# Whole 128-column products in place of four 32-column strips: projections, second expert products of layer 0, first expert products of layer 1

## The chip, the cores and the metric

The kernel runs on one Trainium2 chip, on all eight of its cores. Each core runs the same program on its own data: two cores share one of the four sequences, both compute the first layer for all 512 tokens of it, and each finishes 256 tokens in the second layer. The cores do not talk to each other. The metric is the device time in microseconds of the slowest core; a run's time is a little longer than the span of that core in the profile, which goes from its first to its last instruction.

## What is computed

Two transformer layers over `x` of shape (4, 512, 128). Cut to what matters here (16 heads of 8 columns, 8 experts, 2 of them used per token):

```python
xn = layernorm(x)
# layer 0: plain causal attention, plus a block of its own on the same xn
x = x + causal_attention(xn) + block(xn)
#   block: h = ln(xn); q = h @ Wq + bq; k = h @ Wk + bk; causal attention; a = o @ Wo + bo + xn
#          h2 = ln(a); gate = softmax over the top 2 of h2 @ Wr + br
#          mid = gelu(h2 @ e_w1[e] + e_b1[e])        # 128 -> 512, for each of 8 experts
#          eo  = mid @ e_w2[e] + e_b2[e]             # 512 -> 128
#          result = sum over e of gate[e] * eo[e], plus a
xn = layernorm(x)
# layer 1: attention without a mask, plus a second expert layer
x = x + attention(xn) + moe(xn)
#   moe: h = sum over the token's experts of gelu(xn @ w_in[e] + b_in[e]); y = h @ w_out[e] + b_out[e]; weighted sum
```

All inputs and the output are float32.

## The kernel before

Everything of one sequence stays on the chip. Tokens lie in four tiles of 128. There is one program for each engine, and all of them walk through the same list of steps, `order.plan`, which is spelled out by hand in the string `SCORE`: a letter takes the next step of a chain (M the row maxima of an attention, S its scores, V its products with the values, E and O the first and second products of layer 0's experts, I and J those of layer 1, F the normalization, routing and projections between the layers, H the ends of an attention), and a digit gives the step's PSUM bank. No step is placed by a planner, so the order of the work is the same before and after the change. Engines wait for each other by counting semaphores; a step waits for the step that last used its bank.

On TensorE the products have three shapes, by how much of the 128 x 128 array the kept operand (the one loaded as weights) fills:

- strips, 128 rows by 32 columns: the helper `columns` cuts a kept operand of 128 columns into four pieces of 32 and issues one matmul for each, into 32 PSUM partitions each. Its matmuls have line L1010. Nearly every float32 product goes this way, and the values step has strips of its own (L1152).
- half the rows, 64 by 128: scores and maxima of the attentions, in pairs (L1101, L1105, L1131); the bias product of the gates (L1224) has 48 rows.
- whole, 128 by 128: the first expert products of layer 0 (`split_product`, L1015 to L1017, three products of rounded parts), the transposes (`turn`, L1057) and the matmuls on zeros that `keep_warm` issues (L1024).

A float32 matmul of the program stands in the trace as two weight loads and two matmuls, one pair after the other ("pass" below); the program has 512 strips of second expert products and the trace 1024 records of them. A `split_product` matmul is one record each.

The second expert products of layer 0 (step `expert_out`, layer 0, tile `expert_w_out`): for each expert and each half of the tokens, 2 tiles of 128 tokens x 4 pieces of the 512 middle columns, summed in one bank: 8 products of 128 x 128 by 128. There are 16 such steps, so 128 products. VectorE multiplies each result by its gate and adds it to `acc` (L836).

Of the kernel before, what the change touches and what calls it, by code (L numbers as in the profile page):

```python
# [12 lines left out]
P = 128  # L13
TILES = 4
HEADS, HD = 16, 8

QUADS, QH = 4, 4
# [10 lines left out]
OWN_TILES = TILES // 2  # L28
# [255 lines left out]
def build(nc, x, own, proj_in, proj, w_expert_in, w_expert_out, w_in, w_out, routers, cols, row, expert_bias, out):  # L284
# [3 lines left out]
    with ctx:  # L288
# [698 lines left out]
        def _(eng):  # L987
# [19 lines left out]
            def columns(dst, kept, moving, start=True, stop=True):  # L1007
                for c in range(COLUMN_TILES):
                    some = slice(COLUMN * c, COLUMN * c + COLUMN)
                    ins = eng.matmul(dst[some, :], kept[:, some], moving, start=start, stop=stop)  # L1010
                return ins


            def split_product(dst, kept, moving, first=True, last=True):
                eng.matmul(dst, kept[:, 0], moving[:, 0], start=first, stop=False)  # L1015
                eng.matmul(dst, kept[:, 0], moving[:, 1], start=False, stop=False)  # L1016
                return eng.matmul(dst, kept[:, 1], moving[:, 0], start=False, stop=last)  # L1017
# [23 lines left out]
            for step in order.plan:  # L1041
# [18 lines left out]
                elif kind == "project":  # L1060
# [8 lines left out]
                    dst = bank(step)  # L1069
                    if u == 2 and k == 0:  # L1070
                        eng.wait_ge(vector_done.sem, order.dve["own_T"])
                        ins = columns(dst[:, 0:OWN_TILES * P], proj_qk[:, u, k, :], own_T[:, :])
                    elif k < 2:
                        ins = columns(dst, proj_qk[:, u, k, :], src[:, :])
                    else:
                        for t in range(TILES):
                            ins = columns(dst[:, t * P:(t + 1) * P], src[:, t * P:(t + 1) * P], projs[:, VALUES_OF[u], :])
# [118 lines left out]
                elif kind == "route":  # L1196

                    layer = step[2]
                    src = (normed_T["a"], own_T)[layer]
                    eng.wait_ge(vector_done.sem, order.dve["own_T"] if layer else order.dve["turn", b, "a"])  # L1200
                    dst = bank(step)
                    for t in range(TILES_OF[layer]):
                        ins = columns(dst[:, t * EXPERTS:(t + 1) * EXPERTS], src[:, t * P:(t + 1) * P], router[:, layer, :])
                    ins.then_inc(work_full.sem, 1)
                    work_full.count()
                elif kind == "route_turn":

                    eng.wait_ge(gate_split.sem, 4 * (order.gates.index(step[1:]) + 1))
                    dst = bank(step)
                    parts = gate_part_of[step[2]][:, :, :, :].rearrange("p t n e -> p t (n e)")  # L1210
                    for t in range(TILES_OF[step[2]]):
                        for some in (slice(0, COLUMN), slice(COLUMN, GATE_ROWS)):
                            ins = eng.matmul(dst[some, t * P:(t + 1) * P], parts[:, t, some], ident16[:, :],
                                             start=True, stop=True)
                    ins.then_inc(work_full.sem, 1)
                    work_full.count()
                elif kind == "route_bias":

                    eng.wait_ge(vector_done.sem, order.dve["route_turn", b, step[2]])
                    if b == 0:  # L1220
                        eng.wait_ge(bias_landed.sem, 16 * len(BIAS_PARTS))
                    dst = bank(step)
                    for t in range(TILES_OF[step[2]]):
                        ins = eng.matmul(dst[:, t * P:(t + 1) * P], gateT_of[step[2]][:, t * P:(t + 1) * P],  # L1224
                                         bias_stack[:, step[2], :], start=True, stop=True)
                    ins.then_inc(work_full.sem, 1)
                    work_full.count()
                elif kind == "expert_in":

                    layer, e, k = step[2:]  # L1230
                    if layer == 0 and k == 0:
                        eng.wait_ge(gpsimd_done.sem, order.pool["weight_split", 0, e])
                    if layer == 1 and (e, k) == (0, 0):
                        eng.wait_ge(last_loaded.sem, 16 * LAST_PIECES)
                    eng.wait_ge(vector_done.sem, order.dve["own_T"] if layer else order.dve["a_parts"])
                    dst = pair(step)
                    for f in range(2):
                        if layer:
                            ins = columns(dst[:, f, 0:OWN_TILES * P], win[:, QH * e + 2 * k + f, :], own_T[:, :])
                        else:  # L1240
                            ins = split_product(dst[:, f, :], w_parts[:, e % WEIGHT_SLOTS, :, 2 * k + f, :], a_parts[:, :, :])
                    ins.then_inc(pair_full.sem, 1)
                    assert pair_full.count() == order.pair[step] + 1
                elif kind == "expert_out" and step[2] == 0:
                    e, k = step[3:]
                    eng.wait_ge(outs_loaded[e].sem, 16)
                    eng.wait_ge(probs_ready.sem, order.pair["expert_in", b, 0, e, 1] + 1)
                    dst = bank(step)
                    middle = probs[:, order.slot["expert_in", b, 0, e]]
                    for n, t in enumerate(range(TILES // OUT_HALVES * k, TILES // OUT_HALVES * (k + 1))):  # L1250
                        for f in range(QH):
                            ins = columns(dst[:, n * P:(n + 1) * P], middle[:, f, t * P:(t + 1) * P], expert_w_out[:, e, f, :],
                                          start=f == n == 0, stop=(n, f) == (TILES // OUT_HALVES - 1, QH - 1))
                    ins.then_inc(values_done.sem, 1)
                    assert values_done.count() == order.done[step]
                elif kind == "expert_out":
                    layer, e, k = step[2:]
                    if k == 0:
                        eng.wait_ge(probs_ready.sem, order.pair["expert_in", b, layer, e, 1] + 1)
                    dst = bank(step)  # L1260
                    middle = probs[:, order.slot["expert_in", b, layer, e]]
                    for t in range(OWN_TILES):
                        some = slice(t * P, (t + 1) * P)
                        ins = columns(dst[:, some], middle[:, k, some], wout[:, QH * e + k, :])
                    ins.then_inc(values_done.sem, 1)
                    assert values_done.count() == order.done[step]
# [312 lines left out]
```

## Time and profile before

| | before |
|---|---|
| median of 3 runs | 191.19 us (189.99 to 192.07) |
| profiled execution | 191.14 us |
| span of its slowest core (core 4) | 189.4 us |
| TensorE busy, share of the span | 173.5 us, 92% |
| VectorE, ScalarE, GpSimd | 121.2, 119.9, 65.7 us |

The profiled execution's own time is 191.14 us, 1.7 us over the span of the slowest core. The other cores lie between 184.7 and 189.3 us. In the profile PE stands for a matmul and PEld for a weight load of TensorE, DVE for VectorE, ACT for ScalarE, POOL for GpSimd. A form such as "128\*32 128x128 f32" is the kept operand's rows and columns, then the moving operand's rows and columns. Matmuls overlap, so the durations of single ones add up to more than the time they take together.

### The profile page before, as it was taken

To read this page: it belongs to the slowest core of one execution; us is meant where nothing else is said; L and a number is where in the kernel's file an instruction comes from. 1 tells how busy PE (TensorE), PEld (TensorE's weight loads), DVE (VectorE), ACT (ScalarE), POOL (GpSimd) and SP (SyncE) were. 2 spreads that over 40 slices of the span, in tenths; PEclk is the share of its full clock that TensorE was granted. 3 is DMA by queue.
4 is the path that set the end of the run, shared out by engine and by line. 5 is a ranking of instruction groups with operands and counts; after the bars stand their busy time and mean duration, and the time that the engine had idled before them with its cause. 6 is when DMAs were issued, how large, how long until landed. Compare 5 with 4: busy or idle time off the path is not lost.

```text
span 189.4 us, 6969 instructions; the slowest of 8 cores (184.7 to 189.4 us)
## 1 busy us (share of the span) xinstructions
PE 173.5 (92%) x2981; PEld 105.1 (56%) x2991; DVE 121.2 (64%) x257; ACT 119.9 (63%) x152; POOL 65.7 (35%) x150
## 2 busy tenths in 40 slices
PE   7789978499999999999999999999999997999993
PEld 2245424244346455477888688889964533333562
DVE  3589899758999696938312231015455999998362
ACT  4983848245668877999397959950000938647850
POOL 5643484553346656521122470200002226112100
PEclk9999999859999999999999999999999999999999
DMA  3889753832131420571000000200000350000001
GB/s 70 105 260 227 141 148 88 186 100 57 48 134 50 132 66 10 170 235 50 13 28 3 3 3 35 83 3 3 7 0 0 101 151 12 3 7 9 10 5 31
DMA packets 12656, 13.22 MB, mean 70 GB/s; under 512 B 3656, under 2 KB 9600, under 8 KB 12560
## 3 DMA queue, kind: packets, MB, share of 16 engines
q1 hardware_dynamic: 11472, 11.84, 24.3%
q10 hardware_dynamic: 1152, 0.92, 2.1%
q8 instruction: 24, 0.39, 0.9%
q14 instruction: 8, 0.07, 0.2%
HBM read 6.93 MB, written 0.16 MB: 37 GB/s over the span
## 4 chain that ended last, share of the span: by engine, by line
PE 61%; DVE 22%; DMA 5%; ACT 4%; issue 4%; ACTq 2%; POOL 1%; SPq 0%; DVEq 0%
PE psum L1010 23%; DVE neg_max L641 15%; PE psum L1152 11%; PE psum L1131 6%; PE psum L1101 4%; PE psum L1015 4%; PE psum L1017 4%; PE psum L1016 4%; DMA q_stack<-maxT 3%; PE psum L1024 3%; ACTq L445 2%; ACT v_ones L886 2%; DMA x_in<-x 1%; PE psum L1057 1%; ACT probs L940 1%
## 5 line engine op out<-in xcount | busy, mean ns | idle before, releaser
L641 DVE TENSOR_REDUCE neg_max<-psum 128x2 f32<-128x1024 f32 (+2 forms) x64 | 66.8, 1086 | 9.5 <-PE psum L1105 9.1
L940 ACT ACTIVATE probs<-psum 128x1024 f32<-128x1024 f32 (+1 forms) x64 | 56.4, 918 | 22.7 <-PE psum L1131 22.3
L1152 PE MATMUL psum<-probs,v_ones 128*32 128x256 f32 (+3 forms) x384 | 32.6, 434 | 0.0
L836 DVE SCALAR_TENSOR_TENSOR acc<-psum,gate,acc 128x128 f32<-128x128 f32 x32 | 9.8, 347 | 31.7 <-PE psum L1010 31.5
L1360 POOL TENSOR_SCALAR_AFFINE_SELECT probs<-probs 128x512 f32<-128x512 f32 x32 | 20.2, 640 | 27.0 <-ACT probs L940 26.9
L1010 PE MATMUL psum<-expert_w_out,probs 128*32 128x128 f32 x1024 | 29.2, 273 | 0.0
L1010 PEld LDWEIGHTS psum<-expert_w_out,probs 128*32 128x32 f32 x1024 | 27.7, 110 | 1.2 <-issue 1.0
L1131 PE MATMUL psum<-q_stack,k_stack 64*128 64x256 bf16 (+3 forms) x192 | 21.6, 298 | 6.0 <-DMA q_stack<-maxT 4.0
L980 ACT ACTIVATE probs<-psum,col 128x512 f32<-128x512 f32 (+1 forms) x40 | 23.0, 646 | 3.9 <-PE psum L1017 3.6
L1101 PE MATMUL psum<-k_stack,q_stack 64*128 64x512 bf16 (+3 forms) x136 | 20.2, 327 | 2.5 <-ACT probs L940 0.9
L1131 PEld LDWEIGHTS psum<-q_stack,k_stack 64*128 64x128 bf16 x192 | 7.1, 94 | 18.9 <-DMA q_stack<-maxT 6.4
L876 ACT ACT_TABLE_LOAD x12 | 15.4, 1283 | 3.1 <-issue 2.9
L1324 POOL TENSOR_TENSOR w_parts<-raw_in,w_parts 128x512 fp32r<-128x512 f32 x8 | 10.2, 1278 | 15.9 <-ACT w_parts L962 15.9
L1105 PEld LDWEIGHTS psum<-above,pick 64*128 64x128 bf16 x256 | 11.9, 99 | 5.5 <-issue 2.1
L1101 PEld LDWEIGHTS psum<-k_stack,q_stack 64*128 64x128 bf16 x136 | 7.0, 96 | 13.7 <-issue 5.3
L1152 PEld LDWEIGHTS psum<-probs,v_ones 128*32 128x32 f32 x384 | 9.5, 110 | 7.3 <-issue 3.7
L1105 PE MATMUL psum<-above,pick 64*128 64x64 bf16 x256 | 13.6, 195 | 0.0
L909 ACT ACTIVATE heads_raw<-psum 128x512 f32<-128x512 f32 x1 | 0.6, 597 | 20.5 <-PE psum L1010 20.5
L1015 PE MATMUL psum<-a_parts,w_parts 128*128 128x512 f32 x32 | 13.0, 405 | 0.0
L1016 PE MATMUL psum<-a_parts,w_parts 128*128 128x512 f32 x32 | 12.5, 391 | 0.0
L1017 PE MATMUL psum<-a_parts,w_parts 128*128 128x512 f32 x32 | 12.5, 391 | 0.0
L1024 PE MATMUL psum<-zeros 128*128 128x512 bf16 (+1 forms) x44 | 11.2, 358 | 0.8 <-issue 0.8
(157 smaller groups left out, 214.2 us busy)
## 6 DMA issues: line engine op xcount, KB each, us to landing
raw_in<-w_expert_in SPq DMA_DIRECT2D x8, 256.0 KB, 3.6
expert_w_out<-w_expert_out SPq DMA_DIRECT2D x8, 256.0 KB, 3.5
k_stack<-part SPq DMA_DIRECT2D x14, 128.0 KB, 2.9
q_stack<-part SPq DMA_DIRECT2D x10, 128.0 KB, 3.1
projs<-proj SPq DMA_DIRECT2D x1, 512.0 KB
q_stack<-k_stack SPq DMA_DIRECT2D x4, 128.0 KB, 4.4
k_stack<-part ACTq DMA_DIRECT2D x4, 128.0 KB, 3.6
win<-w_in SPq DMA_DIRECT2D x2, 256.0 KB, 3.6
```

The lines of the kernel that those rows point to most:

```text
L641: eng.tensor_reduce(neg_max[:, q % 2, :, xs[0]:xs[-1] + 1, i], src, AX_X, ALU.max, negate=True).then_inc(vector_done.sem, 1)
L940: eng.activation(dst, src, ACT.Exp, scale=SCALE).then_inc(probs_ready.sem, 1)
L980: ins = eng.activation(probs[:, order.slot[step[:-1]], 2 * k + f, some], two_banks(step)[:, f, some], ACT.Gelu_apprx_tanh if layer else AC ...
L1010: ins = eng.matmul(dst[some, :], kept[:, some], moving, start=start, stop=stop)
L1015: eng.matmul(dst, kept[:, 0], moving[:, 0], start=first, stop=False)
L1016: eng.matmul(dst, kept[:, 0], moving[:, 1], start=False, stop=False)
L1017: return eng.matmul(dst, kept[:, 1], moving[:, 0], start=False, stop=last)
L1101: ins = eng.matmul(dst[:, a, col0:col0 + keys], queries[:, i * P:(i + 1) * P], seen, start=True, stop=not CAUSAL[u])
L1105: ins = eng.matmul(dst[:, a, col0:col0 + HALF], pick[rows_of, upper, :], above[rows_of, upper, :], start=False, stop=upper == 1)
L1131: ins = eng.matmul(dst[:, a, n * width:(n + 1) * width], k_stack[slot][rows_of, head, j * P:(j + 1) * P], q_stack[slot][rows_of, head, que ...
L1152: ins = eng.matmul(sum_bank[COLUMN * c:COLUMN * c + V_COLS, q0:q1], v_ones[u][:, j, g // 2 * QH + c, col0:col0 + V_COLS], probs[:, order.s ...
L1360: eng.affine_select(out=diagonal, in_=diagonal, compare_op=ALU.is_ge, fill=no_chance, base=0, pattern=[[0, QH], [1, P]], channel_multiplie ...
```

## The change

A new helper `product` issues one matmul with all 128 columns of the kept operand. Three places use it, or the same thing written out: the query and key projections (`project` with k below 2), the first expert products of the last layer (`expert_in`, layer 1), and the second expert products of layer 0. All else that went through `columns` (the value projections, the turns and spreads, the output projections, the routing, the second expert products of layer 1) stays in strips.

```diff
+            def product(dst, kept, moving):
+                return eng.matmul(dst, kept, moving, start=True, stop=True)
+
...
-                        ins = columns(dst[:, 0:OWN_TILES * P], proj_qk[:, u, k, :], own_T[:, :])
+                        ins = product(dst[:, 0:OWN_TILES * P], proj_qk[:, u, k, :], own_T[:, :])
                     elif k < 2:
-                        ins = columns(dst, proj_qk[:, u, k, :], src[:, :])
+                        ins = product(dst, proj_qk[:, u, k, :], src[:, :])
...
-                            ins = columns(dst[:, f, 0:OWN_TILES * P], win[:, QH * e + 2 * k + f, :], own_T[:, :])
+                            ins = product(dst[:, f, 0:OWN_TILES * P], win[:, QH * e + 2 * k + f, :], own_T[:, :])
...
-                            ins = columns(dst[:, n * P:(n + 1) * P], middle[:, f, t * P:(t + 1) * P], expert_w_out[:, e, f, :],
-                                          start=f == n == 0, stop=(n, f) == (TILES // OUT_HALVES - 1, QH - 1))
+                            ins = eng.matmul(dst[:, n * P:(n + 1) * P], middle[:, f, t * P:(t + 1) * P],
+                                             expert_w_out[:, e, f, :], start=f == n == 0,
+                                             stop=(n, f) == (TILES // OUT_HALVES - 1, QH - 1))
```

The order of steps is untouched on every engine; VectorE and ScalarE issue the same instructions. On TensorE four matmuls become one. Two places show it, with the tiles named as out<-in and the kept and moving columns after them.

TensorE in the middle of the expert stage: a run of second expert products (`expert_w_out`) stands between the gates' bias product and two values steps (`v_ones`). Before:

```order
L1131 MATMUL psum<-q_stack,k_stack 128x256 x4
L1131 MATMUL psum<-q_stack,k_stack 128x128 x4
L1224 MATMUL psum<-bias_stack,gateT 128x128 x4
L1010 MATMUL psum<-expert_w_out,probs 32x128 x64
L1152 MATMUL psum<-probs,v_ones 32x256 x4
```

Changed:

```order
L1135 MATMUL psum<-q_stack,k_stack 128x256 x4
L1135 MATMUL psum<-q_stack,k_stack 128x128 x4
L1228 MATMUL psum<-bias_stack,gateT 128x128 x4
L1256 MATMUL psum<-expert_w_out,probs 128x128 x16
L1156 MATMUL psum<-probs,v_ones 32x256 x4
```

The run of 64 strips is 16 whole products, in the same place; the values behind it are strips as before, so the array's shape now changes between the two rows where it did not.

TensorE at the end of the expert stage: first expert products (`a_parts`, whole), the long run of second ones, the output projection of an attention (`projs`, strips) in the middle of it, then the matmuls on zeros, the transposes, and the projections and first expert products of layer 1 (`proj_qk`, `win`). Before:

```order
L1017 MATMUL psum<-a_parts,w_parts 128x512
L1010 MATMUL psum<-expert_w_out,probs 32x128 x192
L1010 MATMUL psum<-projs,headsT 32x128 x16
L1010 MATMUL psum<-expert_w_out,probs 32x128 x64
L1024 MATMUL psum<-zeros 128x512 x19
L1057 MATMUL psum<-ident,normed_h 128x128 x4
L1024 MATMUL psum<-zeros 128x512 x3
L1010 MATMUL psum<-normed_T_h,proj_qk 32x512 x4
L1010 MATMUL psum<-own_T,proj_qk 32x256 x4
L1010 MATMUL psum<-own_T,win 32x256 x8
```

Changed:

```order
L1021 MATMUL psum<-a_parts,w_parts 128x512
L1256 MATMUL psum<-expert_w_out,probs 128x128 x48
L1010 MATMUL psum<-projs,headsT 32x128 x16
L1256 MATMUL psum<-expert_w_out,probs 128x128 x16
L1028 MATMUL psum<-zeros 128x512 x19
L1061 MATMUL psum<-ident,normed_h 128x128 x4
L1028 MATMUL psum<-zeros 128x512 x3
L1015 MATMUL psum<-normed_T_h,proj_qk 128x512
L1015 MATMUL psum<-own_T,proj_qk 128x256
L1015 MATMUL psum<-own_T,win 128x256 x2
```

The first and the second expert products are now both whole, and the output projection stands alone as strips between whole products.

## Rows read from the trace of the kernel before

**Rows 1.** The page's first part: busy us (share of span) and instructions, each engine.

```profile
PE 173.5 (92%) x2981; PEld 105.1 (56%) x2991; DVE 121.2 (64%) x257; ACT 119.9 (63%) x152; POOL 65.7 (35%) x150
```

**Rows 2.** Busy time by stretch; after the engines TensorE's granted clock, DMA share, GB/s.

```profile
core 4: us, PE busy (x) PEld busy (x) DVE busy (x) ACT busy (x) POOL busy (x), PEclk, DMA share, GB/s
80.00:139.60 59.60, 59.60 (x1274) 49.64 (x1264) 18.98 (x53) 38.83 (x55) 12.57 (x20) 1.00 0.12 37
```

**Rows 3.** Waits from 80 to 139.6: who waited, for whom, total us, times, longest.

```profile
DVE acc L836 <- PE psum L1010: 30.4, 13, 8.8
```

**Rows 4.** Chain that ended last, 80 to 140.5 us: start, us until next piece, what.

```profile
96.31 5.38 PE psum L1010 x192
...
102.12 0.43 PE psum L1015
102.55 0.24 PE psum L1016
...
109.36 3.63 PE psum L1010 x128
112.99 0.65 PE psum L1152 x16
113.64 0.43 PE psum L1015
114.07 0.23 PE psum L1016
...
124.75 14.98 PE psum L1010 x544
```

**Rows 5.** Groups by form: count | busy us, mean ns of one; second experts, projections, first experts.

```profile
L1010 PE MATMUL psum<-expert_w_out,probs 128*32 128x128 f32 x1024 | 29.2, 273 | 0.0
L1010 PEld LDWEIGHTS psum<-expert_w_out,probs 128*32 128x32 f32 x1024 | 27.7, 110 | 1.2 <-issue 1.0
L1010 PE MATMUL psum<-normed_T_h,proj_qk 128*32 128x512 f32 x24 | 3.0, 598 | 1.2 <-DVE normed_T_h L546 1.0 <-issue 0.2
L1101 PEld LDWEIGHTS psum<-heads_raw,heads_inv 64*128 64x128 f32 x24 | 2.0, 186 | 2.0 <-POOL above L1277 1.0 <-issue 0.4 <-DVE neg_max L641 0.3
L1016 PEld LDWEIGHTS psum<-a_parts,w_parts 128*128 128x128 f32 x32 | 6.0, 188 | 1.1
```

**Rows 6.** Timeline of PE at four transposes and at the zeros' matmuls: start, us, what, count.

```profile
77.94 0.66 PE L1057 MATMUL psum<-ident,normed_h 128*128 128x128 f32 x4
139.89 4.05 PE L1024 MATMUL psum<-zeros 128*128 128x512 bf16 x18 [0.16 <-issue]
```

**Rows 7.** Those four transposes alone: duration ns min/median/max, first and last start.

```profile
L1057 PEld LDWEIGHTS psum<-ident,normed_h x4: 138/140/143, 77.9 to 78.2; 128*128 128x128 f32 x4
L1057 PE MATMUL psum<-ident,normed_h x4: 272/272/328, 77.9 to 78.3; 128*128 128x128 f32 x4
```

**Rows 8.** Zeros' matmuls by form, as in rows 5.

```profile
L1024 PE MATMUL psum<-zeros 128*128 128x512 bf16 x34 | 9.2, 381 | 0.8 <-issue 0.8
```

**Rows 9.** Chain again, around the projections and the first products of layer 1.

```profile
9.02 1.10 PE psum L1010 x8
10.15 0.76 DVE head_sums L573
...
27.62 1.04 PE psum L1010 x8
28.68 0.61 ACT part L911
...
145.40 1.10 PE psum L1010 x8
...
146.52 0.61 ACT heads_raw L909
...
156.17 1.17 PE psum L1010 x20
...
157.37 0.04 DVE maxT L652
```

## The prediction

> **What bounds the kernel now.** I read the page's busy times first, then a table by stretch, the waits, the chain that ended last, and last the groups by form for durations. TensorE is busy for 92% of the span [rows 1], which alone says little, since matmuls overlap. The table by stretch says where it decides: from 80 to 139.6 us, the expert stage of layer 0, it is busy for all of 59.60 us at a granted clock of 1.00, while VectorE is busy for 18.98 and ScalarE for 38.83 us [rows 2]. In that stretch VectorE waits 30.4 us for the second expert products [rows 3]; no wait of a TensorE matmul is listed there. The chain is TensorE's own work from end to end [rows 4]. So a microsecond more or less there moves the end by a microsecond. All 128 second expert products of layer 0 lie in it. Of the other changed products, only those that stand on the chain count, at four places [rows 9]; elsewhere TensorE comes early and waits for VectorE.
>
> **Part 1: the second expert products, a pass.** A strip product is four strips side by side, in two passes. Two runs on the chain give pace and entry: 192 records (48 sets of four) take 5.38 us and 544 records (136 sets, with the output projection's eight) take 14.98 [rows 4], so a set takes (14.98 - 5.38) / 88 = 0.1091 us, and 5.38 - 48 x 0.1091 = 0.14 is left for changing into strips. The run of 128 agrees: 3.63 - 32 x 0.1091 = 0.14. A product is thus 0.218 us in strips.
>
> A whole product streams the same 128 columns in each of two passes, 256 passes in all, with a load of 128 columns before each. The trace has no such pass, so I bound it. From below: 128 to 512 moving columns add 598 - 273 = 325 ns, 0.85 ns a column, so 128 columns stream in 0.108 us. The load: 128 columns in place of 32 add 186 - 110 = 76 ns, 0.79 ns a column, 0.101 us for 128 (all [rows 5]). So a load fits under a stream, with almost nothing to spare, if it may run under it at all. The nearest row is the transposes, whole and float32, 128 columns, a load each: four in 0.66 us, of which the first record is 0.328, so (0.66 - 0.328) / 3 = 0.111 [rows 6, 7]; the last digit of 0.66 makes this 0.109 to 0.112. I take 0.110, between it and the strips: 256 x (0.110 - 0.1091) = +0.2 us. The low end is 256 x (0.108 - 0.1091) = -0.3.
>
> The high end comes from the first expert products, whole and with a load as long (188 ns [rows 5]): the 47 after the first one of the last run take from 114.07 to 124.75, 0.2272 us each [rows 4]. The zeros' matmuls, as wide and whole but with bfloat16, go at (4.05 - 0.381) / 17 = 0.2158 [rows 6, 8]. If those 0.0114 us are the price of a long load, it is 256 x 0.0114 = +2.9 us here. I take the transposes since their moving operand is plain float32 at 128 columns, as here.
>
> Does the load hide? The first expert products say yes: 0.2158 plus a load of 0.101 in a row would be 0.317, and they take 0.227 [rows 4 to 6]. The Trainium skill, TensorE: Matmul & The Clock Gate, Part 3 (packing small matmuls), says that a weight load overlaps matmuls in flight only where its row group differs. A whole product fills all row groups each time, so by that rule no load would hide here and the time would be that of rival C; the trace disagrees at 0.227 against 0.317, though no row shows it for 128 moving columns of plain float32 in the whole array.
>
> **Part 2: changes of shape.** Entering strips costs 0.14 us, from half rows or from whole. Entering a whole product costs more, since its first load is longer: 0.43 - 0.24 = 0.19 after half rows and 0.43 - 0.23 = 0.20 after strips [rows 4]; I use 0.20. Between products of one shape nothing shows. Entering half rows is as dear from either, so it drops out. The 128 products lie in six runs:
> 1. Scores before, values (strips) behind: +0.06 in, +0.14 out.
> 2. Scores before, scores behind: +0.06.
> 3. First experts before, values behind: -0.14 in, +0.14 out.
> 4. Bias product before, values behind: +0.06, +0.14.
> 5. First experts before, output projection (strips) behind: -0.14, +0.14.
> 6. Output projection before, zeros behind: +0.20. What leaves the run is fill, as the next real work waits for VectorE's normalization of the sums.
>
> Sum: 0.20 + 0.06 + 0 + 0.20 + 0 + 0.20 = +0.66 us. VectorE's 32 gate products have the waits of [rows 3] as cover: they only come later. ScalarE, busy for 38.83 of 59.60 us, is free for what reaches it later.
>
> **Part 3: projections and layer 1.** Passes stream as many columns as before, with loads far shorter than the streams. What is new is the first load out of a wait, 0.101 against 0.025 us by the 0.79 ns a column: +0.08 at 9.02, at 145.40 and at 156.17, and +0.06 at 27.62, which follows maxima. Behind each, another engine stands on the chain (VectorE at 10.15 and 157.37, ScalarE at 28.68 and 146.52 [rows 9]) and passes it on. The products at 156.17 are followed by the turn of the maxima in strips, for which VectorE waits: +0.14. Sum +0.44 us. The value projection, routing and later strips of layer 1 also change shape once more, but TensorE waits for VectorE behind them; if that cover were gone, each would cost 0.14.
>
> **Sum.** +0.2 + 0.66 + 0.44 = +1.3 us on the profiled execution's 191.14 (span 189.4, 1.7 around it): 192.5 us, +0.7%. The median of the three runs, 191.19, is as good as the same.
>
> **Rivals.**
> A, the forecast: loads hide, shapes cost. From 191.5 (low pass, part 3 covered) to 193.3 (pass of 0.112).
> B, slower, one mechanism: a long load costs something in every pass, as the first expert products' 0.0114 us may show. +2.9 + 1.1 = 195.1 us. For it: the same load, in the whole array. Against: the transposes, which would then take 0.120 and not 0.111; but their load is the shorter one, 140 ns a record [rows 7] where 128 columns otherwise take 186, so they don't settle it. The point where it decides: 1% is 1.91 us, less 1.10 for parts 2 and 3, over 256 passes: a pass of 0.1123 us and more makes it slower.
> C, no load hides: 256 x 0.101 + 1.1 = +27, 218 us. Against it stands the 0.227 of part 1.
> D, no loss: 768 fewer matmuls and as many fewer loads relieve TensorE's issue, and the shape changes are partly pulled under other work: -0.3 to 0, 190.8 to 191.1 us. Against it: a set of strips takes 0.109, and its stream alone 0.108, so issue costs no more than a hundredth now; and the 0.14 and 0.20 stand openly on the chain.
>
> **How the numbers follow.** A 0.72, B 0.13, C 0.05, D 0.10. The time is A's, 192.5. The range reaches to B at the top and a little under D at the bottom, 190.6 to 195.3, and leaves out C and the tails. About 1%, 189.3 to 193.1 us, is what a measurement of this kernel can tell from no change, by the spread of the three runs. A lies inside but near the edge: 0.10 of its 0.72 I count as slower. So slower 0.28 (B, C, that part), same 0.69, faster 0.03, for which no row holds the 1.9 us that it needs.
>
> **What would show it.** Pass pace: run 2, now 48 records, should take 48 x 0.110 + 0.20 = 5.5 us against 5.38; with B 6.0, with C 10.3. Shapes: the first expert product behind a values step should still show 0.43 on the chain, and so should no second expert product behind a first one; values behind second products should show 0.14 extra where they showed none. The stretch from 80 to the last second expert product should grow by 0.9 us, with the clock still at 1.00. The forecast is wrong if that stretch shrinks, if a pass is over 0.112, or if the time moves outside it.

## The result, and the profile after

The changed kernel takes 191.63 us (median; 190.75 to 193.92) against 190.47 (189.24 to 194.62) for the one before, measured beside each other: a ratio of 1.0094, 95% interval 1.0071 to 1.0117, so about +1.8 us of 190.5 by the ratio, with +1.35 to +2.2 as its bounds. It is taken over the runs in the faster of the two states that either kernel shows, and so is not the quotient of the two medians (1.0061). 192.5 and +0.7% had been forecast.

Single executions differ by more than the change: the two that were profiled took 190.80 us (changed) and 191.14 (before). One reason stands in the profiles. On four cores of before and on two of the changed kernel the granted clock is 0.50 (1.2 GHz, the lower of TensorE's two levels) for a stretch that begins 9.5 to 10.7 us after the start. The first projections take 3.1 to 3.7 us on these cores and 1.9 to 2.0 on the others, and what follows comes later. In 21 of the changed kernel's 22 executions the slowest core has a mean clock below 0.994. So stages are compared below, and not spans. Numbers by core are taken, here and in the experiments, from cores that show the full granted clock in the stretch spoken of.

Part 1 of the changed kernel's page answers [rows 1]. Below it, from part 3, stands the queue that carries the engines' instructions: packets, MB, share of 16 DMA engines.

```profile
PE 176.9 (94%) x2139; PEld 107.8 (57%) x2139; DVE 120.9 (64%) x257; ACT 119.9 (63%) x152; POOL 65.8 (35%) x150
...
q8 instruction: 17, 0.28, 0.6%
```

TensorE has 1,694 records fewer (2981 + 2991 before) and is busy for 3.4 us longer. The second line had no part in the forecast; the page of before has `q8 instruction: 24, 0.39, 0.9%` there. It will matter.

The expert stage as a stretch, from the first of the first expert products to the end of the last second one, and below it the wait that answers [rows 3]:

```profile
core 0: us, PE busy (x) PEld busy (x) DVE busy (x) ACT busy (x) POOL busy (x), PEclk, DMA share, GB/s
79.81:139.87 60.06, 60.06 (x495) 50.97 (x496) 18.02 (x52) 37.87 (x54) 12.02 (x20) 1.00 0.12 35
```

```profile
DVE acc L836 <- PE psum L1256: 31.2, 14, 8.7
```

TensorE is still busy for all of it, at the full clock, and VectorE still waits. Before, the same stretch went from 80.92 to 139.73, 58.81 us, so the change costs 1.25 us here. The chain of waits through it, core 0 (start, us until the next piece, what):

```profile
86.43 3.77 PE psum L1256 x32
90.19 0.36 PE psum L1156 x8
...
90.61 0.43 PE psum L1019
...
95.45 5.55 PE psum L1256 x48
...
104.16 0.23 PE psum L1021
104.39 1.79 PE psum L1256 x16
106.18 1.00 PE psum L1156 x8
...
108.69 3.77 PE psum L1256 x32
112.46 0.79 PE psum L1156 x16
...
124.37 10.72 PE psum L1256 x96
135.09 1.01 PE psum L1010 x32
136.10 3.77 PE psum L1256 x32
```

Two numbers come out of these rows. **A pass:** two runs stand directly behind first expert products, which are whole as well (the 0.23 at 104.16 is the last of one such run), so no shape changes: 10.72 / 96 = 0.1117 us, and 1.79 / 16 = 0.112. **Entering whole products from half rows:** 5.55 - 48 x 0.1117 = 0.19, and 3.77 - 32 x 0.1117 = 0.20. Before, the values step behind the first run took 0.22 (start 91.17 there), and the one behind the fourth 0.65 [rows 4]; now 0.36 and 0.79, 0.14 more each. The first expert product behind it still shows 0.43. So 256 x (0.1117 - 0.1091) = +0.67 us is the pass, and the remaining 0.58 are the shapes.

The groups by form, to be read beside [rows 5] (count | busy us, mean ns | idle before):

```profile
L1256 PE MATMUL psum<-expert_w_out,probs 128*128 128x128 f32 x256 | 30.0, 277 | 0.0
L1256 PEld LDWEIGHTS psum<-expert_w_out,probs 128*128 128x128 f32 x256 | 29.2, 192 | 0.8 <-issue 0.5
```

A load of 128 columns shows 192 ns where one of 32 showed 110, and yet a pass of 0.112 us comes out: most of the load lies under the matmul ahead of it.

The end of layer 1 gets shorter. From the end of the expert stage to the end of the span all eight cores now take 49.11 to 49.17 us; before, they took 49.38 to 50.41, 49.89 in the mean. On the chain of before, core 4, the last transfer of turned maxima stands for 2.24 us:

```profile
175.47 0.30 DVE maxT L652
...
175.79 2.24 DMA q_stack<-maxT
...
178.08 0.61 PE psum L1131 x8
```

On the chain of the changed kernel, core 0, TensorE goes through the same place on its own work and the transfer is not there:

```profile
174.22 1.00 PE psum L1156 x16
175.22 0.49 PE psum L1010 x20
```

In the front the opposite happened on core 1. The chain at the second transfer of turned maxima of the first attention, first before, then after:

```profile
33.62 0.20 DVE maxT L652
33.81 2.27 DVE neg_max L641 x3
```

```profile
31.65 1.78 SPq L445
...
33.48 0.57 SPq L1444
...
34.09 3.02 DMA q_stack<-maxT
```

Before, VectorE's maxima were the chain there. After, one issue of a `k_stack` transfer on SP takes 1.78 us in place of some 0.6, the 256 KB load behind it (L1444, `raw_in<-w_expert_in`) is issued 0.61 us ahead of the small transfer where it had been 1.76, and the transfer takes 3.02 us and holds the chain. This pair of cores is a clear case, not the whole picture: that transfer was late on four of the eight cores of before too (2.4 to 4.3 us), and on seven of the eight after. How much the front loses is taken from all profiles, further down.

### The profile page after: what moved, and what is told of

Same layout as the page of the kernel before. It is cut to its first block, busy times and chain, and to the rows that moved or that the text cites. A ratio compares the mean times of both kernels' runs of the same rounds, so it can differ in the third digit from the quotient of the medians.

```text
span 189.0 us, 5275 instructions; the slowest of 8 cores (186.7 to 189.0 us)
## 1 busy us (share of the span) xinstructions
PE 176.9 (94%) x2139; PEld 107.8 (57%) x2139; DVE 120.9 (64%) x257; ACT 119.9 (63%) x152; POOL 65.8 (35%) x150
## 4 chain that ended last, share of the span: by engine, by line
PE 75%; DVE 12%; DMA 3%; ACT 3%; issue 3%; SPq 2%; POOL 1%; DVEq 0%; ACTq 0%
PE psum L1256 16%; PE psum L1156 12%; PE psum L1105 9%; DVE neg_max L641 8%; PE psum L1010 6%; PE psum L1135 6%; PE psum L1015 6%; PE psum L1028 5%; PE psum L1019 4%; PE psum L1021 4%; PE psum L1020 4%; ACT probs L940 2%; PE psum L1061 2%; DMA x_in<-x 2%; SPq L445 2%
## 5 line engine op out<-in xcount | busy, mean ns | idle before, releaser
L1156 PE MATMUL psum<-probs,v_ones 128*32 128x256 f32 (+3 forms) x384 | 31.5, 422 | 0.0
L1256 PE MATMUL psum<-expert_w_out,probs 128*128 128x128 f32 x256 | 30.0, 277 | 0.0
L1256 PEld LDWEIGHTS psum<-expert_w_out,probs 128*128 128x128 f32 x256 | 29.2, 192 | 0.8 <-issue 0.5
L1135 PE MATMUL psum<-q_stack,k_stack 64*128 64x256 bf16 (+3 forms) x192 | 21.1, 291 | 3.2 <-DMA q_stack<-maxT 2.7
L1105 PE MATMUL psum<-k_stack,q_stack 64*128 64x512 bf16 (+3 forms) x136 | 19.4, 315 | 2.4 <-ACT probs L940 1.0
L1028 PE MATMUL psum<-zeros 128*128 128x512 bf16 (+1 forms) x54 | 14.2, 363 | 0.0
L1109 PE MATMUL psum<-above,pick 64*128 64x64 bf16 x256 | 13.1, 189 | 0.0
```

The costliest lines, as they stand in the source:

```text
L1028: eng.matmul(sum_bank[:, 0:sum_cols], zeros[:, 0:P], zeros[:, 0:sum_cols], start=not open_sum, stop=not open_sum)
L1105: ins = eng.matmul(dst[:, a, col0:col0 + keys], queries[:, i * P:(i + 1) * P], seen, start=True, stop=not CAUSAL[u])
L1109: ins = eng.matmul(dst[:, a, col0:col0 + HALF], pick[rows_of, upper, :], above[rows_of, upper, :], start=False, stop=upper == 1)
L1135: ins = eng.matmul(dst[:, a, n * width:(n + 1) * width], k_stack[slot][rows_of, head, j * P:(j + 1) * P], q_stack[slot][rows_of, head, que ...
L1156: ins = eng.matmul(sum_bank[COLUMN * c:COLUMN * c + V_COLS, q0:q1], v_ones[u][:, j, g // 2 * QH + c, col0:col0 + V_COLS], probs[:, order.s ...
L1256: ins = eng.matmul(dst[:, n * P:(n + 1) * P], middle[:, f, t * P:(t + 1) * P], expert_w_out[:, e, f, :], start=f == n == 0, stop=(n, f) == ...
```

## The experiments

The reasons to be tested: the expert stage (pass and shapes, theory 1, against the rivals that the expectations name), the front (theory 3), and, once the instruction packets had been seen, their place in time (theory 4). Theory 2, that the loss lies in the other edits, is the rival of the first two runs. "Stretch" is the expert stage by its records, 0.07 longer than on the chain: 58.88 us before, 60.13 after, on all eight cores. "Tail" is the rest of the span behind it. "First values to heads" is the front's stretch from the first product with values to the first matmul on `head_sums`.

**Second expert products alone.** Against before:

```diff
-                            ins = columns(dst[:, n * P:(n + 1) * P], middle[:, f, t * P:(t + 1) * P], expert_w_out[:, e, f, :],
...
+                            ins = eng.matmul(dst[:, n * P:(n + 1) * P], middle[:, f, t * P:(t + 1) * P],
+                                             expert_w_out[:, e, f, :], start=f == n == 0,
...
```

> Only the second expert products of layer 0 are whole; projections and layer 1's first expert products stay in strips. By the expert stretch I mean, on the chain of waits, from the first first-expert product to the end of the last second-expert product: 58.81 us before, 60.06 in the changed kernel. Theory 1 (a whole pass takes 0.1117 us where a set of strips takes 0.1091, +0.66 over 256 passes, and changes of shape cost +0.6): the stretch is 60.06 again, and the time is 1.2 to 1.5 us over the kernel before, since what layer 1 gains in the changed kernel is missing here. Theory 2 (the loss sits in the other edits, at the projections and in layer 1): the stretch stays at 58.8 and the time at that of before.

Measured: stretch 60.13 to 60.15 on all cores; the front's two projections of `normed_T_x`, from the first matmul of one to the end of the other, 9.01 us on six cores as before (9.2 on two); tail 49.35 to 50.27 as before. The ratio is 1.0038 (0.9996 to 1.0080), which by itself does not exclude zero. The mean span of all cores with a mean clock of 0.997 and more is less scattered than the slowest core: 187.84 us in these executions against 186.68 in those of before that ran beside them, +1.16. The whole +1.25 of the stretch belongs to these products, and neither the front nor the tail does.

**All of the rest of the change.** The other edits (projections and layer 1's first expert products), without this one.

```diff
-                        ins = columns(dst, proj_qk[:, u, k, :], src[:, :])
+                        ins = product(dst, proj_qk[:, u, k, :], src[:, :])
...
-                            ins = columns(dst[:, f, 0:OWN_TILES * P], win[:, QH * e + 2 * k + f, :], own_T[:, :])
+                            ins = product(dst[:, f, 0:OWN_TILES * P], win[:, QH * e + 2 * k + f, :], own_T[:, :])
...
```

> The reverse: projections and layer 1's first expert products are whole, the second expert products stay in strips. Theory 1: the expert stretch is 58.81 as before; behind it the work of layer 1 is 0.2 to 0.3 us shorter, since three steps and the matmuls on zeros between them now have one shape, while the two projections ahead cost 0.1: time within 0.3 us of before, rather below. The prediction's part 3 would have +0.44 us. Theory 2: the time of the changed kernel, +1.2 us.

Measured: stretch 58.88 to 59.35 (three cores at 58.9; the others paused for a few tenths in the strips, for which I have no cause), projections of the front 9.11 against 9.01, tail 49.12 to 49.24 on all eight, and the front's second transfer late on seven of eight. Ratio 0.9986 (0.9947 to 1.0025); mean span of the cores with a clock of 0.997 and more 186.39 against 186.68. What these edits add in the front they get back in the tail.

**Whole only behind first expert products** (56 of the 128).

```diff
...
+                            if (e, k) in ((2, 1), (4, 0), (4, 1), (5, 0), (5, 1), (6, 0), (6, 1)):
+                                ins = eng.matmul(dst[:, n * P:(n + 1) * P], middle[:, f, t * P:(t + 1) * P],
+                                                 expert_w_out[:, e, f, :], start=f == n == 0,
+                                                 stop=(n, f) == (TILES // OUT_HALVES - 1, QH - 1))
+                            else:
+                                ins = columns(dst[:, n * P:(n + 1) * P], middle[:, f, t * P:(t + 1) * P], expert_w_out[:, e, f, :],
+                                              start=f == n == 0, stop=(n, f) == (TILES // OUT_HALVES - 1, QH - 1))
```

> Second expert products are whole only in the two runs that follow whole first expert products (7 steps of 16, 56 of 128 products, 112 of 256 passes), and in strips elsewhere; all else as before. There a whole product saves the 0.14 us of going into strips and pays it behind, where strips follow. Theory 1: no price for shapes, only 112 passes x 0.0026 = +0.29: the expert stretch is 59.10. Rival (the whole loss of 1.25 us is a price per product, however it is placed): 1.25 x 56 / 128 = +0.55, stretch 59.36.

The chain of this kernel, at its last whole run:

```profile
103.91 1.79 PE psum L1253 x16
...
123.60 10.72 PE psum L1253 x96
134.32 4.50 PE psum L1010 x160
```

Stretch 59.16 to 59.18: +0.29, which is 112 passes x 0.0026, with shape changes that cancel (0.14 saved at the entry of each run, 0.14 paid behind it). Ratio 1.0007 (0.9957 to 1.0057). Even a whole run whose change of shape costs nothing on balance loses by its pass. The tail is 49.36 to 49.48 on all eight cores, shorter than before's on most, though nothing was edited there: the instruction packet of theory 4, below, starts at least 3.0 us behind the last transfer's issue.

**Two pieces of 64 columns** in place of one of 128, which halves each load and leaves the stream.

```diff
...
+                            for c in range(2):
+                                some = slice(HALF * c, HALF * c + HALF)
+                                ins = eng.matmul(dst[some, n * P:(n + 1) * P], middle[:, f, t * P + HALF * c:t * P + HALF * c + HALF],
+                                                 expert_w_out[:, e, f, :], start=f == n == 0,
+                                                 stop=(n, f) == (TILES // OUT_HALVES - 1, QH - 1))
```

> The second expert products go in two pieces of 64 kept columns each; all else as before. This halves the load ahead of each matmul (about 0.05 us for 64 columns) and leaves the streams as they are. Theory 1, that the whole pass of 0.1117 us is set by its 128-column load and not by its stream: two pieces side by side go at the strips' 0.109 us a set. The shapes then cost +0.14 at each of four places where strips follow, +0.16 where strips come before, and 0.02 more at the other entries: +0.8, stretch 59.6. Rival (leaving the four-strip arrangement costs 0.0026 us a pass whatever the load): 0.1117 us a set, stretch 60.3.

Chain and groups of this kernel:

```profile
96.24 5.39 PE psum L1254 x96
...
124.99 10.63 PE psum L1254 x192
```

```profile
L1254 PEld LDWEIGHTS psum<-expert_w_out,probs 128*64 128x64 f32 x512 | 27.8, 137 | 1.4 <-issue 1.2
```

(10.63 - 5.39) / 48 = 0.1092 us for a pair of halves: the strips' pace. Stretch 59.62 to 59.64; the 0.50 us to the changed kernel are 256 x (0.1117 - 0.1092) = 0.64 less in the passes and some 0.1 more in the shapes (an entry of 0.15 now also at the two runs behind first expert products, and 0.05 less at the four other entries). Ratio 1.0004 (0.9957 to 1.0050). So what makes the whole pass dearer goes away when the load is cut, with the stream unchanged: at 128 moving columns the load of 128 sets the pace. Whether the cut helps because each load is shorter, or because a half is loaded into other columns than those of the matmul ahead of it, this run does not separate. With 256 moving columns, in layer 1, the price is gone as well: 8 whole passes take 1.92 us there and 8 sets of strips 1.86 (both rows below), less their entries (1.92 - 0.20) / 8 = (1.86 - 0.14) / 8 = 0.215.

**Output projection whole too**, against the changed kernel, which takes away the one place where strips stand between whole runs.

```diff
-                            ins = columns(dst[:, some], heads[:, some], projs[:, OUT_OF[u] + n, :],
+                            if u == 0:
+                                ins = eng.matmul(dst[:, some], heads[:, some], projs[:, OUT_OF[u] + n, :],
...
```

> The changed kernel with the output projection that stands inside the last run of second expert products whole too (4 products, all else as there). Theory 1: two changes of shape go, 0.14 into its strips and 0.20 back; 8 passes add 0.02: the expert stretch is 60.06 - 0.32 = 59.74 us. Rival (the whole loss of 1.25 us sits in the passes): 60.1.

```profile
126.75 10.72 PE psum L1260 x96
137.47 0.89 PE psum L1197 x8
138.36 3.57 PE psum L1260 x32
```

Its 8 passes take 0.89 us (0.111 each) instead of 1.01, and the run behind them 3.57 instead of 3.77: the 0.20 of entry is gone and so is the change into strips. Stretch 59.81 to 59.84, 0.32 less, as expected. Ratio 1.0032 (0.9981 to 1.0083), against before. The prices of these shapes are right.

**First products of layer 1 alone.**

```diff
-                            ins = columns(dst[:, f, 0:OWN_TILES * P], win[:, QH * e + 2 * k + f, :], own_T[:, :])
+                            ins = product(dst[:, f, 0:OWN_TILES * P], win[:, QH * e + 2 * k + f, :], own_T[:, :])
```

> Only the first expert products of layer 1 are whole. Theory 1: the expert stretch stays at 58.81 us; from layer 1's projections to its first second-expert product the work is 0.1 us shorter, and the rest of layer 1 0.15 us shorter, as in the kernel with projections and first products whole, for the zeros' matmuls between these steps no longer change the array's shape. Ahead of the expert stretch everything is as before (0.09 us between the two projections of the start and the longer landings of the second maxima, both seen with whole projections, are missing). Time 0.3 to 1 us under before. Prediction's part 3: +0.22 us at this place.

A miss. The tail should have become shorter, and it stayed at 49.96 to 50.36. From the projections' start to the first second product of layer 1 it did save 0.09 us, and the row maxima behind the gates start 0.25 us earlier (18.02 us behind the stage, where cores 2 and 7 of before have 18.27), but the last transfer then took long on every core. The chain of core 4:

```profile
173.86 0.45 PE psum L1010 x17
174.31 2.99 DMA q_stack<-maxT
```

Ratio 1.0014 (0.9958 to 1.0070). A packet of the instruction queue started 0.6 to 1.2 us behind that transfer's issue on every core. This is where theory 4 comes from. TensorE's instructions are fetched in packets: the kernel with the second expert products alone has 1,536 records fewer and exactly 6 packets fewer (18 in place of 24), so there is one packet of 16 KB for each 256 records. How many instructions stand ahead of a place then decides when the next packet comes. The DMA view of before, core 0, in the 2 us from that issue (the second row: KB, us to landing):

```profile
q8 instruction: 1, 0.02, 4.5%
...
q_stack<-maxT SPq DMA_DIRECT2D x1, 32.0 KB, 3.0
```

In the changed kernel, core 0, the same view has no instruction packet, and the landing takes 1.9.

**Projections alone.**

```diff
-                        ins = columns(dst, proj_qk[:, u, k, :], src[:, :])
+                        ins = product(dst, proj_qk[:, u, k, :], src[:, :])
```

> Only the query and key projections are whole. Theory 1: +0.09 us between the two projections of the first 30 us, nothing at the projections of layer 1, expert stretch 58.81. Theory 3 (whole projections also move the start of the block's attention, so that the second transfer of maxima meets the loads of expert weights: in the changed kernel it ended 1.65 to 2.86 us after its issue on all eight cores, with strips as projections on most cores at 1.46): the stretch from the first values step to the first turn of heads' sums is over 23.65 us on most cores, and the time 0.3 to 1 us over before. If theory 3 is wrong, that stretch is 23.63 on most cores as before.

Core 6, the chain at the front's second transfer:

```profile
33.87 3.34 DMA q_stack<-maxT
```

Late on all eight cores, first values to heads 23.79 to 24.95 us; ratio 1.0057 (1.0008 to 1.0106). The projections themselves cost only 0.10 (9.11 against 9.01). Theory 3 holds for the front: its loss is a transfer's. It is not all of this kernel's loss: a packet also starts 0.4 to 1.3 us behind the last transfer's issue on all eight cores, and the tail is 50.05 to 50.74 on the six with the full clock, where the mean of before is 49.89.

**Before, with the zeros' matmuls ahead of layer 1 in quarters.** 19 matmuls become 76, with the same moving columns in all: more instructions for nothing more to compute.

```diff
-                for _ in range(WARM[step]):
-                    eng.matmul(sum_bank[:, 0:sum_cols], zeros[:, 0:P], zeros[:, 0:sum_cols], start=not open_sum, stop=not open_sum)
+                pieces = 4 if step == ("turn", 0, "y") else 1
+                wide = sum_cols // pieces
+                for _ in range(pieces * WARM[step]):
+                    eng.matmul(sum_bank[:, 0:wide], zeros[:, 0:P], zeros[:, 0:wide], start=not open_sum, stop=not open_sum)
```

> The kernel before, with the 19 matmuls on zeros ahead of the last transposes issued as 76 of a quarter of the columns: same columns, 114 more TensorE instructions (loads and matmuls), nothing else. Theory 4: TensorE's instructions come by transfers of 16 KB on the instruction queue (24 for its 5972 instructions), and where one starts 0.2 to 0.95 us behind the issue of the last transfer of maxima, that transfer ends up to 0.8 us later. The 114 instructions move the fetch about 2.5 us ahead there, out of the way: the tail from the end of the expert stretch to the end is 49.4 us on all eight cores, where before it is 49.4 to 50.4. Against theory 4: the tails spread as before. The expert stretch stays 58.81; the time is 0 to 1 us under before.

Core 5, the chain where the transfer stood:

```profile
170.96 1.00 PE psum L1154 x16
171.96 0.49 PE psum L1010 x20
```

The transfer is off the chain on all eight cores, the tail 49.37 to 49.41 on the four cores where the clock was full, and the ratio is 0.9940 (0.9898 to 0.9981): 114 more instructions make the kernel faster. The quarters do nothing else: from 4.7 us behind the stage on, the 46 steps of VectorE on core 4 start within 0.002 us of those on core 7 of before, where the last transfer had landed in 1.80 us.

**The changed kernel with the same quarters.** The same shift should do harm here, since nothing was late there.

> The changed kernel with the same quartered zeros. There the fetch starts 2.8 to 3.4 us behind the issue of the last maxima, and all eight tails are 49.1 us. Theory 4: 114 more instructions bring the fetch about 2.5 us ahead, to 0.3 to 0.9 us behind the issue, so on most cores the last transfer of maxima ends later and the tail is 49.4 to 50.1 us. Against theory 4: all tails stay at 49.1. The expert stretch stays at 60.06.

Core 4:

```profile
174.03 0.45 PE psum L1010 x17
174.47 3.01 DMA q_stack<-maxT
```

The packet came back to 0.2 to 1.1 us behind the issue, the tail to 49.48 to 51.30. The tail shows the harm; the ratio to before, 1.0067 (1.0033 to 1.0101), does not, as it is no higher than the changed kernel's own 1.0094. The mean span of cores with a clock of 0.997 and more does point that way, 188.44 us against 187.51 in the changed kernel, but these executions did not run beside each other.

**The changed kernel with six of the first fifteen zeros' matmuls in quarters,** to move the front's packet back ahead.

```diff
-                        for _ in range(EARLY):
-                            eng.matmul(psum[:, 0, :], zeros[:, 0:P], zeros[:, :], start=True, stop=True)
+                        for n in range(EARLY):
+                            pieces = 4 if n < 6 else 1
+                            wide = TILES * P // pieces
+                            for _ in range(pieces):
+                                eng.matmul(psum[:, 0, 0:wide], zeros[:, 0:P], zeros[:, 0:wide], start=True, stop=True)
```

> The changed kernel with 6 of its 15 first matmuls on zeros issued as 24 of a quarter of the columns: same columns, 36 more TensorE instructions, as many as the whole projections take away ahead of the second maxima. Theory 4 for the front: with whole projections a 16 KB instruction transfer starts 2.6 us ahead of the issue of the second transfer of maxima (with strips 4.1 to 4.8), the load of expert weights behind it is issued 1.1 us ahead and not 1.75, and the maxima wait for it. With the 36 instructions back, the second transfer of maxima ends 1.46 us behind its issue on most cores, and from the first values step to the first turn of heads' sums it is 23.65 us on most cores, where the changed kernel had 23.65 to 24.87. Rival (the 0.09 us by which whole projections come later moves it): late on most cores, as before. Time: 0.4 to 0.8 us under the changed kernel, so +0.5% against before.

Core 1, the chain at the front's second transfer:

```profile
33.63 0.20 DVE maxT L652
33.83 2.27 DVE neg_max L641 x3
```

The chain of before is back, with whole projections in place (9.10 to 9.21 us), and the 256 KB load is issued 1.76 us ahead of the transfer again (32.09 to 33.85). First values to heads is 23.62 to 23.64 on seven of eight cores; in the changed kernel it was 23.65 to 24.87. So it was the packet, and not the 0.10 us of the projections, that shifted the loads. Ratio 1.0013 (0.9956 to 1.0070).

**Layer 1's first products whole, with the quarters of the zeros,** the version that the runs point to.

> Layer 1's first expert products whole, all else in strips, and the 19 matmuls on zeros quartered, so that the instruction transfer lies away from the last transfer of maxima (with whole first products alone it started 0.6 us behind its issue on all cores, and the tail was 50.2). Theories 1 and 4: expert stretch 58.81, tail 49.2 us on undisturbed cores (49.4 with quartered zeros alone), front as before. Time 0.6 to 1 us under before.

Ratio 0.9930 (0.9886 to 0.9975), from three runs. The tail goes down to 49.13 to 49.15 on the three cores where the packet starts 1.0 to 1.7 us ahead of the transfer, 0.25 below the quarters alone, so layer 1's first products give the whole of that gain. On three others the packet starts 0.3 behind and the tail is 49.5 to 49.8. By its ratio it beats before, but can't be told from the quarters alone (0.9940).

## Why the prediction came out as it did

**What bounds the kernel: held.** TensorE is the chain through the expert stage before and after, at the full clock, and 1.25 us more there are 1.25 us later at its end, on every core. That VectorE's gate products only come later held as well.

**Part 1, the load hides: held, the size missed.** The Trainium skill, TensorE: Matmul & The Clock Gate, Part 3 (packing small matmuls), says in its list of what overlaps that a load overlaps matmuls in flight only where the row group differs. By that rule, and the forecast's estimates of stream and load, a pass here would take 0.108 + 0.101 = 0.209 us; the trace disagrees with 0.1117 for 128 moving columns of plain float32 in the whole array. The size was missed: I took 0.110, between the transposes and the strips, and +0.2 us; it is 0.1117 and +0.67. The transposes' own 0.111 would have been nearer (+0.5), and its upper figure of 0.112 hit it. What I called "almost nothing to spare" was less than nothing: with halves of 64 columns, and so shorter loads, the pair goes at 0.1092. The term was mis-sized because I averaged toward a row with a short load.

**Part 2, shapes: held, 0.58 where +0.66 was forecast.** Entering whole products 0.19 to 0.20 us, strips behind them 0.14, nothing between first and second expert products, 0.43 unchanged. The output projection's experiment took away just what its two changes had been priced at. The stretch grew by 1.25 and not by 0.9, all of the difference from the pass.

**Part 3: failed in layer 1, and in the front a transfer was overlooked.** In the front's projections the chain took 0.10 us more, where I had summed 0.14 for them and the one at 9.02 (there it was 0.01). In layer 1, I had +0.30. The cores show -0.25: a tail of 49.38 and 49.40 on the best two cores of before (49.37 to 49.41 with the quarters), and of 49.13 after. Of this, some 0.03 lie ahead of the projections, 0.07 between them and the cast of the maxima, and 0.15 between the gates and the row maxima behind them. I had overlooked that a matmul on zeros, which is whole, stands between the two steps of first products: in strips the shape changed on both sides of it, and now it doesn't. The chain of core 1, before and then after:

```profile
150.84 1.86 PE psum L1010 x32
152.70 0.32 PE psum L1024
153.02 1.10 PE psum L1010 x20
```

```profile
153.75 1.92 PE psum L1015 x8
155.68 0.22 PE psum L1028
155.89 0.86 PE psum L1015 x4
156.75 0.20 PE psum L1010 x4
```

3.28 us before, 3.20 after, turn of the maxima included, where I had put +0.22 on it. Why the gates' 0.15 follows I have not tested.

**Not in the prediction at all: the instruction packets.** In the tail they had cost 0.3 to 1.0 us on five of the eight cores of before, and the change moved the packet away: 49.89 in the mean to 49.13, of which 0.25 are layer 1's products, so -0.5. In the front it moved one in. Over the profiles of the kernels with strips as projections and of those with whole ones (the one with early quarters and the last one left aside), 31 of 38 cores with whole projections take over 23.8 us from the first values to heads, and 14 of 47 cores with strips, for which no packet accounts. The mean goes from 23.86 to 24.39, and that of the stretch behind it, up to the output projection, from 11.31 to 11.66, together +0.9; with the early quarters both are back, at 23.70 and 11.24. In the two main profiles alone the loss is smaller: 23.96 before and 24.34 after, and none behind it (11.5 and 11.4).

**The sum.** +1.25 (expert stage) + 0.1 + 0.9 (front) - 0.76 (tail) = +1.5 us, inside the measured +1.35 to +2.2. That the forecast of +1.3 lies near this is luck in good part: the pass was 0.47 too low and the shapes 0.08 too high, Part 3 in layer 1 was 0.55 too high, with the wrong sign, and the packets, which I did not have, leave +0.4 between front and tail; these errors nearly cancel. The metric is the slowest of eight cores, and packets and clock hit the cores unequally. The mean span of cores with a clock of 0.997 and more is 187.51 us in the changed kernel and 186.2 to 186.7 in the three sets of executions of before for which cores are on record, so +0.8 to +1.3; what the choice of the slowest core adds to this stays open. B, with a price of 0.0114 per pass, and C are excluded by the pace of 0.1117, and D by the +1.25 of the stage; the price of a long load is there, but 0.0026.

## What to carry to other kernels

Where the kept operand fills 128 columns and only 128 columns of float32 move, fewer instructions bought nothing here: the load sets a pace of 0.1117 us against 0.1091 for four strips. So look at how long the load stands beside the stream, and then at the shapes on both sides of every run, matmuls on zeros included. Changing the number of instructions also moves the fetches of the instruction queue, so look in the DMA view at what starts within a microsecond of each small transfer on the chain; a few instructions more that compute nothing can be worth more than the edit (0.9940 here).

## What the runs showed of the hardware that was not expected

TensorE's instructions came in packets of 16 KB (0.39 MB in 24), one for each 256 records. Of the 104 cores in the thirteen profiles, 43 have a packet that starts 0.2 to 1.3 us behind the issue of the last transfer of maxima (32 KB), and there it landed after 2.2 to 3.3 us; on the 61 others it landed after 1.8 to 1.9. In the front a packet did harm in another way: on 37 cores, all of kernels with whole projections, it started within 0.3 us of an issue on SP, and that issue stood for 1.1 to 2.2 us; on the 67 others it stood for 0.6. This brought the next load against the transfer. That the packet's place is the cause is shown by moving it three times, twice to good and once to harm (in the tail, not in the whole time), each as expected. Through which resource it holds up a transfer that goes through another queue, no run here shows.
